# First attention's norm weights applied by ScalarE and VectorE, and a straight-line expert stage with GpSimd finishing the output rows

**Trace summary.** The page is one execution under the profiler, slowest core; times in us unless marked ns, Lnnn a source line. Parts: engine busy times, 40 slices in busy tenths (PEclk is TensorE's granted clock), DMA queues, the critical chain, the costliest instruction groups (busy, mean ns, idle before and its releaser), DMA issues.

```text
span 677.3 us, 18188 instructions
## 1 busy us (share of the span) xinstructions
PE 584.1 (86%) x5605; PEld 453.8 (67%) x5606; DVE 415.9 (61%) x1163; ACT 381.4 (56%) x1114; POOL 420.5 (62%) x522
## 2 busy tenths in 40 slices
PE   2588999999999999999799999898998679888883
PEld 2367777777787777777545766666766548777772
DVE  0465666667766666666127878888988635555552
ACT  1256666666676676667516776575766415444440
POOL 5556767787667777784265767598996652333332
PEclk9979999999999999999999999899999969999997
DMA  4040655444445556990000000000000132222220
GB/s 171 18 154 17 264 165 161 129 135 127 120 145 163 163 163 179 289 276 12 1 0 2 1 4 2 9 18 33 18 33 26 57 102 71 69 67 60 65 59 8
DMA packets 46326, 60.27 MB, mean 89 GB/s; under 512 B 2612, under 2 KB 41783, under 8 KB 45760
## 3 DMA queue, kind: packets, MB, share of 16 engines
q1 hardware_dynamic: 43488, 53.26, 27.0%
q0 software_dynamic: 2784, 6.32, 2.7%
HBM read 18.26 MB, written 41.77 MB: 89 GB/s over the span
## 4 chain that ended last, share of the span: by engine, by line
PE 33%; POOL 22%; issue 17%; DVE 17%; DVEq 6%; ACT 1%; DMA 1%; POOLq 0%; SPq 0%; ACTq 0%
POOL kvn L506 7%; DVEq L387 4%; PE bank L1321 4%; DVE rs L860 4%; PE bank L1169 3%; PE bank L1307 3%; PE bank L1351 3%; PE bank L1297 3%; POOL kvn L513 3%; POOL pr L532 3%; POOL sc L498 2%; POOL kk_all L526 2%; PE bank L1219 2%; PE bank L1209 2%; PE bank L1200 2%
## 5 line engine op out<-in xcount | busy, mean ns | idle before, releaser
L532 POOL TENSOR_TENSOR pr<-pr,rsum 128x512 f32<-128x512 f32 x64 | 66.6, 1041 | 72.4 <-DVE rsum L868 72.4
L1169 PE MATMUL bank<-kvT,pw 128*128 128x256 f32 x384 | 101.6, 390 | 2.3 <-ACT qbd_all L671 1.4
L845 DVE TENSOR_REDUCE nmax<-bank 128x4 f32<-128x512 f32 x64 | 41.3, 686 | 100.4 <-PE bank L1200 100.4
L663 ACT ACTIVATE pr<-bank,nmax 128x128 f32<-128x128 f32 x256 | 91.2, 389 | 2.3 <-DVE nmax L845 2.3
L860 DVE TENSOR_TENSOR rs<-bank,cst 32x512 f32<-32x512 f32 x128 | 87.9, 687 | 2.3
L642 POOL DMA_INDIRECT out<-qbd_all,ids x39 | 38.3, 983 | 77.8 <-DVE qbd_all L1118 75.1
L682 ACT ACTIVATE prT<-bank 128x512 f32<-128x512 f32 x64 | 38.2, 597 | 73.9 <-PE bank L1209 73.9
L1169 PEld LDWEIGHTS bank<-kvT,pw 128*128 128x128 f32 x384 | 70.0, 196 | 11.7 <-ACT qbd_all L671 2.3
L1219 PE MATMUL bank<-prT,kvu 128*128 128x256 f32 x256 | 71.5, 402 | 3.5 <-ACT prT L682 3.5
L1228 PE MATMUL bank<-wvo,uT 128*128 128x128 f32 x512 | 65.7, 281 | 2.2 <-ACT uT L691 2.2
L1228 PEld LDWEIGHTS bank<-wvo,uT 128*128 128x128 f32 x512 | 59.6, 191 | 11.8 <-ACT uT L691 11.8
(11 more groups left out here) (144 smaller groups left out, 1302.7 us busy)
## 6 DMA issues: line engine op xcount, KB each, us to landing
sorted_rows<-fillb SPq DMA_DIRECT2D x14, 2441.5 KB, 11.5
kvraw<-kv_rows SPq DMA_DIRECT2D x16, 256.0 KB, 3.0
qbd_all<-sorted_rows SPq DMA_DIRECT2D x27, 128.5 KB, 2.1
x<-x_tiles SPq DMA_DIRECT2D x1, 2048.0 KB, 8.0
w1s<-moe_w SPq DMA_DIRECT2D x1, 2048.0 KB, 9.0
w2s<-moe_w SPq DMA_DIRECT2D x1, 2048.0 KB, 13.3
kk_all<-sorted_rows SPq DMA_DIRECT2D x12, 128.5 KB, 2.1
rowb<-rows SPq DMA_DIRECT2D x1, 1024.0 KB, 7.3
```

The costliest lines, as they stand in the source:

```text
L532: pool.tensor_tensor(pv, pv, rsum[q][:, 0:PAIRS].rearrange("p (a k) -> p a k", k=1) .to_broadcast([P, PAIRS, P]), ALU.mult).then_inc(p_nor ...
L663: last = act.activation(pr[q][:, p * P:(p + 1) * P], bS[q][:, p * P:(p + 1) * P], ACT.Exp, bias=nmax[q][:, p:p + 1], accum_out=esum[q][:, ...
L845: dve.tensor_reduce(nmax[q][:, 0:PAIRS], bS[q][:].rearrange("p (a k) -> p a k", a=PAIRS), AX.X, ALU.max, negate=True).then_inc(max_done, 1)
L1169: last = pe.matmul(out[:, a * GB * S:(a + 1) * GB * S], w[:, p * P:(p + 1) * P], kv.rearrange("p (b k) -> p b k", b=GB)[:, :, first:first ...
```

**Starting point.**

| what | value |
|---|---|
| time, median of 3 (lowest to highest) | 681.65 us (680.64 to 682.62) |
| profiled execution, its own time | 679.08 us |
| its span in the trace | 677.3 us |
| PE busy | 584.1 us (86%) |
| POOL busy | 420.5 us (62%) |
| DVE busy | 415.9 us (61%) |
| ACT busy | 381.4 us (56%) |
| chain that ended last, by engine | PE 33%, POOL 22%, issue 17%, DVE 17%, DVEq 6% |
| POOL multiply of `pr`, L532, x64 | 66.6 us busy, mean 1041 ns |
| POOL indirect store of a block, L642, x39 | 38.3 us busy, mean 983 ns |

**Task.**

```python
def layer_norm(x, g, b):
    mu = jnp.mean(x, axis=-1, keepdims=True)
    var = jnp.var(x, axis=-1, keepdims=True)
    return (x - mu) * jax.lax.rsqrt(var + EPS) * g + b

# first attention: x = ctx_1024, latents = norm(x) (norm without weights)
xn = layer_norm(x, gamma_x, beta_x)
ln = layer_norm(latents, gamma_l, beta_l)
q = (ln @ Wq).reshape(b, m, h, d)
k_x, v_x = split(xn @ Wkv)
k_l, v_l = split(ln @ Wkv)
k_x = rope_rotate_k(k_x)
attn = softmax(q * scale @ concatenate([k_x, k_l]).T)
x = x + (attn @ concatenate([v_x, v_l])) @ Wo
...
# second block, after its attention: x = x + o @ wo + bo
idx = jnp.argmax(hn2 @ gate_w + gate_b, axis=-1)
mid = jax.nn.relu(jnp.einsum('th,ehf->etf', hn2, w1) + b1[:, None, :])
y = jnp.einsum('etf,efh->eth', mid, w2) + b2[:, None, :]
return x + y[idx, jnp.arange(hn2.shape[0])].reshape(b, s, h)
```

**Patch.** In the first attention POOL no longer multiplies by the norm's weights or adds the offsets. ACT applies them as scale and bias per partition in the copy of the transposed rows (two instructions of half the columns instead of one), and DVE in the copy of the plain rows (a multiply and an add instead of one copy); POOL's order within a slot changes, and the statistics are taken a group earlier relative to their use. In the third stage the loops of all engines are written out, the experts' numbers are loaded once per block and engine, and the copy of the row ids and the residual add go from DVE to POOL. The column vectors are loaded earlier.

```diff
-K_N = K_MB1 + E * FC
+K_X = K_MB1 + E * FC
+K_N = K_X + 4
...
-            with eng.Fori(first, ITER - 1) as i:
+            with eng.Fori(first, ITER - 2) as i:
                 for j in range(UN):
                     slot(i, j)
-            for i in range(ITER - 1, ITER + 1):
+            for i in range(ITER - 2, ITER + 1):
                 for j in range(UN):
                     slot(i, j)
...
-        def blocks_pipeline(eng, slot):
-
-            for n in range(-2, 4):
-                slot(n, n % 2)
-            with eng.Fori(2, (BLOCKS - 1) // 2) as i:
-                slot(2 * i, 0)
-                slot(2 * i + 1, 1)
-            for n in range(2 * ((BLOCKS - 1) // 2), BLOCKS + 4):
+        def blocks_pipeline(slot):
+
+            for n in range(-1, BLOCKS + 1):
                 slot(n, n % 2)
...
             load_kv(0, 0)
+            sp.dma_start(colv[:], cols).then_inc(cols_in, 16)
             load_kv(1, 1)
...
             sp.dma_start(x1[:], x_tiles).then_inc(x_in, 16)
-            sp.dma_start(colv[:], cols).then_inc(ffn_in, 16)
             sp.dma_start(fw[:], ffn_w).then_inc(ffn_in, 16)
...
-            with sp.Fori(1, BLOCKS // NR) as i:
-                for r in range(NR):
-                    load_rows(NR * i + r, r)
-            for n in range(NR * (BLOCKS // NR), BLOCKS):
+            for n in range(NR, BLOCKS):
                 load_rows(n, n % NR)
...
-            def ln_gain(g, par):
-                pool.wait_ge(z_ready, g + 1)
-                z = kvn[par].rearrange("p (b d) -> p b d", b=GB)
-                pool.tensor_tensor(z, z, lng.rearrange("p (b d) -> p b d", b=1).to_broadcast([P, GB, D]),
-                                   ALU.mult).then_inc(zg_own, 1)
-
-            def ln_offset(g, par):
-                pool.wait_ge(zg_own, g + 1)
-                z = kvn[par].rearrange("p (b d) -> p b d", b=GB)
-                pool.tensor_tensor(z, z, lnb.rearrange("p (b d) -> p b d", b=1).to_broadcast([P, GB, D]),
-                                   ALU.add).then_inc(kvn_ready, 1)
-
             def rope_add(m, g, par, v):
                 pool.wait_ge(rope_mul, m + 1)
                 if v == 0:
@@ -534,17 +515,17 @@
 
             def slot(i, j):
                 s, g, jj = UN * i + j, 2 * i + j // GB, j % GB
-                if jj == 2 and valid(g + 2, GROUPS):
-                    ln_gain(g + 2, j // GB)
-                if j % 2 == 1 and valid(g + 1, GROUPS):
-                    rope_add(2 * (g + 1) + jj // 2, g + 1, (j // GB + 1) % 2, jj // 2)
+                even, m, np_ = j % 2 == 0, 2 * (g + 1) + jj // 2, (j // GB + 1) % 2
+                if jj == 0 and valid(g + 2, GROUPS):
+                    ln_scale(g + 2, j // GB)
+                if jj == 3 and valid(g + 1, GROUPS):
+                    rope_add(m, g + 1, np_, 1)
                 if valid(s, B):
                     normalise(s, j % 2)
-                if jj == 1 and valid(g + 2, GROUPS):
-                    ln_scale(g + 2, j // GB)
+                if jj == 0 and valid(g + 2, GROUPS):
                     ln_apply(g + 2, j // GB)
-                if jj == 2 and valid(g + 2, GROUPS):
-                    ln_offset(g + 2, j // GB)
+                if jj == 1 and valid(g + 1, GROUPS):
+                    rope_add(m, g + 1, np_, 0)
 
             pipeline(pool, slot)
...
+            def result_rows(n, q, r):
+
+                pool.wait_ge(hr_in[r], 16 * (n // NR + 1))
+                wait(pool, out_sent[q], 16 * (n // 2))
+                pool.tensor_copy(ids[q][:], hr[r][:, 2 * D:ROW]).then_inc(m_ids, 1)
+                pool.wait_ge(m_yb, n + 1)
+                pool.tensor_tensor(ys[q], yb[q], hr[r][:, D:2 * D], ALU.add).then_inc(m_y, 1)
+
             for n in range(BLOCKS):
+                result_rows(n, n % 2, n % NR)
                 pool.wait_ge(m_y, n + 1)
                 pool.wait_ge(m_ids, n + 1)
...
+            act.wait_ge(cols_in, 16)
...
-                act.activation(kvT[par][:], bX[:], ACT.Copy).then_inc(kvT_ready, 1)
+                for h in range(2):
+                    col = K_X + 2 * h
+                    last = act.activation(kvT[par].rearrange("p (b h k) -> p b h k", b=GB, h=2)[:, :, h, :],
+                                          bX[:].rearrange("p (b h k) -> p b h k", b=GB, h=2)[:, :, h, :],
+                                          ACT.Identity, scale=colv[:, col:col + 1], bias=colv[:, col + 1:col + 2])
+                last.then_inc(kvT_ready, 1)
...
+            of = {}
+
             def slot3(n, q):
                 if valid(n + 1, BLOCKS):
-                    e1 = expert(act, n + 1)
-                    w1_copy(n + 1, 1 - q, e1)
+                    of[n + 1] = expert(act, n + 1)
+                    w1_copy(n + 1, 1 - q, of[n + 1])
                 if valid(n, BLOCKS):
-                    e0 = expert(act, n)
-                    relu_half(n, q, e0)
-            blocks_pipeline(act, slot3)
+                    relu_half(n, q, of[n])
+            blocks_pipeline(slot3)
...
             def kvu_copy(g, par):
-                dve.wait_ge(kvn_ready, g + 1)
+                dve.wait_ge(z_ready, g + 1)
                 wait(dve, u_psum, GB * (g - 1))
-                dve.tensor_copy(kvu[par][:], kvn[par][:]).then_inc(kvu_ready, 1)
+                apart(dve)
+                rows = "p (b d) -> p b d"
+                z, u = kvn[par].rearrange(rows, b=GB), kvu[par].rearrange(rows, b=GB)
+                dve.tensor_tensor(u, z, lng.rearrange(rows, b=1).to_broadcast([P, GB, D]),
+                                  ALU.mult).then_inc(kvg_own, 1)
+                dve.wait_ge(kvg_own, g + 1)
+                dve.tensor_tensor(u, u, lnb.rearrange(rows, b=1).to_broadcast([P, GB, D]),
+                                  ALU.add).then_inc(kvu_ready, 1)
...
+            ln_stats(0, 0)
+            dve.wait_ge(ln_rows, 4)
+            dve.wait_ge(cols_in, 16)
...
-                if jj == 1 and valid(g + 2, GROUPS):
-                    ln_stats(g + 2, par)
+                if jj == 3 and valid(g + 3, GROUPS):
+                    g_half[0] = i + 1 + par
+                    ln_stats(g + 3, (par + 1) % 2)
...
-            def result(n, q, r, e):
+            def result(n, q, e):
                 dve.wait_ge(m_2_psum, n + 1)
                 wait(dve, m_y, n - 1)
                 dve.tensor_tensor(yb[q], bk[5 + q][:, 0:D], rowb[:, bass.ds(e * D + R_MB2 * D, D)],
                                   ALU.add).then_inc(m_yb, 1)
-                dve.wait_ge(m_yb, n + 1)
-                sent = n // 2 if isinstance(n, int) else n_half[0]
-                wait(dve, out_sent[q], 16 * sent)
-                dve.tensor_copy(ids[q][:], hr[r][:, 2 * D:ROW]).then_inc(m_ids, 1)
-                dve.tensor_tensor(ys[q], yb[q], hr[r][:, D:2 * D], ALU.add).then_inc(m_y, 1)
-
-            n_half = [None]
-
-            def slot3(n, k):
-
-                e1 = expert(dve, n) if valid(n, BLOCKS) else None
-                e2 = expert(dve, n - 1) if valid(n - 1, BLOCKS) else None
+
+            of = {0: expert(dve, 0)}
+
+            def slot3(n, q):
+
                 if valid(n + 1, BLOCKS):
-                    hT_copy(n + 1, (k + 1) % 2)
+                    hT_copy(n + 1, 1 - q)
                 if valid(n, BLOCKS):
-                    relu_half(n, k % 2, e1)
+                    relu_half(n, q, of[n])
                 if valid(n - 1, BLOCKS):
-                    result(n - 1, (k - 1) % 2, (k - 1) % NR, e2)
-
-            for n in range(-2, NR):
-                slot3(n, n % NR)
-            with dve.Fori(1, (BLOCKS - 1) // NR) as i:
-                for k in range(NR):
-                    n_half[0] = 3 * i + (k - 1) // 2
-                    slot3(NR * i + k, k)
-            for n in range(NR * ((BLOCKS - 1) // NR), BLOCKS + 4):
-                slot3(n, n % NR)
+                    result(n - 1, 1 - q, of[n - 1])
+                if n >= 0 and valid(n + 1, BLOCKS):
+                    of[n + 1] = expert(dve, n + 1)
+
+            blocks_pipeline(slot3)
...
             def kv_transposes(g, par):
-                pe.wait_ge(kvn_ready, g + 1)
+                pe.wait_ge(z_ready, g + 1)
                 wait(pe, kvT_ready, g)
                 for b in range(GB):
                     last = pe.transpose(bX[:, b * P:(b + 1) * P], group(kvn[par], b), ident)
...
-            def slot3(n, k):
+            def slot3(n, q):
                 if valid(n + 1, BLOCKS):
-                    rows_transpose(n + 1, (k + 1) % NR)
+                    rows_transpose(n + 1, (n + 1) % NR)
                 if valid(n, BLOCKS):
-                    layer1(n, k % 2)
+                    layer1(n, q)
                 if valid(n - 1, BLOCKS):
-                    e1 = expert(pe, n - 1)
-                    layer2(n - 1, (k - 1) % 2, e1)
-
-            for n in range(-2, NR):
-                slot3(n, n % NR)
-            with pe.Fori(1, (BLOCKS - 1) // NR) as i:
-                for k in range(NR):
```

(31 more changed lines are left out.)

**Estimate beforehand.** PE was taken to bound the first stage and DVE's chain the third, where PE would bind after the change. The sum was 681.65 - 10 - 2 - 13 = 657 us, with a range of 647 to 669 us.

**Outcome.** The edit cost 1.1% of the run time.

The changed kernel takes 690.99 us (689.92 to 692.02, 4 runs) against 682.13 us for the kernel before in the same comparison: a recorded ratio of 1.0106, interval 1.0078 to 1.0135 (the two medians alone give 1.013). It is slower by about 1%; 657 us was forecast. The profiled execution took 691.74 us, with a span of 689.9 us. Executions of one kernel differ: seven of the kernel before had spans of 678.7 to 687.2 us at mean granted clocks of 0.973 to 0.957, and each trace shows one execution.

The account below looks back on a forecast made before the run.

Parts of the forecast that it names:

- PE is the engine to feed in the first attention, and can win back only its idle time: First stage: PE, busy 46.39 of 50 us at full clock, gains only from its idle time.
- Taking two passes of 1.27 us from POOL shortens PE's wait for the softmax multiply; 12 us gained: First stage: two thirds of PE's 15.8 us wait, 0.7 us in 14 groups, 10 us, plus 2 us for first groups.
- the 2 for the first groups: First stage: the first groups fill the pipeline through the same passes, put at 2 us more saved.
- DVE and ACT take the replacements beside PE: First stage: DVE and ACT, busy 31.51 and 34.28 of 50 us, take POOL's removed work beside PE.
- The other way round: Strongest opposing case, first and third stages: delayed softmax rows and starved queues, time near 690 us; chance of slower 0.03.
- a delayed reciprocal: First stage, opposing case: DVE's longer kvu copy ahead of a reciprocal holds up softmax rows by some 1 us a group.
- a starved third stage: Third stage, opposing case: straight-line code starves the queues by 0.5 us a block.
- The third stage gains 13 us: Third stage: 0.35 us saved in each of 38 blocks, 13 us.
- DVE's chain falls from 2.81 us a block: Third stage: halving expert-number loading and moving ids and residual leaves DVE near 2.2 us a block.
- PE binds near 2.45: Third stage: PE then binds, 2.3 us a block back to back, about 2.45 us with hand-overs.
- The second stage stays: Second stage: stays as it is, with no term in the sum.

**Why the prediction was wrong.**

**Main cause.** The change made each group of the first attention wait for a buffer. POOL normalises the rows of the group after next into the buffer that DVE still has to read for the values' plain rows. Before, POOL did it after the second softmax multiply of a group, and never waited for DVE there. The change moved it ahead of that multiply. It also made DVE's work until the buffer is released longer (a copy of 0.43 us became a multiply and an add, 1.4 us; only the multiply reads the buffer, but the add gives the signal), and that work comes at the end of a row of other DVE work. POOL stood still 2.72 us a group (35.3 us between 60 and 340 us), then worked 3.13 us, and PE waited 2.2 us a group for its softmax rows, where it had waited 1.2. The first attention took 359.2 us instead of 341.9. With DVE's multiply and add moved to the start of the slot, ahead of the row maxima, and everything else of the change kept, PE has no idle time from 200 to 250 us, the first attention ends at 317.3 us and the kernel takes 648.92 us, 0.951 of before.

Point by point:

- *PE is the engine to feed in the first attention, and can win back only its idle time.* Right in the main. With DVE's work moved ahead PE is busy 50.00 of 50 us; over the whole first attention its idle time fell from 47.5 us before to 27.1, and its busy time from 294.4 to 290.2. That is a gain of 24.6 us, twice the 12 forecast.
- *Taking two passes of 1.27 us from POOL shortens PE's wait for the softmax multiply; 12 us gained.* This is the step that failed. The passes did go: POOL is busy 27.82 instead of 35.83 us from 200 to 250 us. But POOL's order, and what it waited for, set the end. The prediction subtracted busy time and put the wait of the moved normalising for its buffer at nothing. PE's wait grew from 15.8 to 28.9 us between 60 and 340 us, and the stage lost 17.3 us where 12 were to be gained. With POOL's order alone put back PE's wait for POOL was gone and the kernel took 670.61 us, so shorter POOL work can end that wait, once nothing new holds POOL up. Two smaller slips: of the two passes only one, at 164.97 us, stood ahead of the multiply that PE waited for (at 166.20 us in the trace of before; the other follows at 167.20), and of the 12 us the 2 for the first groups rested on no row.
- *DVE and ACT take the replacements beside PE.* Wrong in its place, not in its amount. DVE has the time (32.78 of 50 us busy from 200 to 250 us after), but its `kvu` came late for both that wait for it, POOL and PE. With DVE's two passes as one copy (the values then lack weights and offsets) the first attention ended at 341.7 us: 0.95 us less DVE work in a group gave back 17.5 us. Of that, 12.3 us are idle time of PE and 5.2 busy time: the stretches of lower clock that the changed kernel has here were gone. With POOL's order put back PE waited 1.10 us a group for `kvu` instead (16.1 us between 60 and 340 us).
- *The other way round was priced as a delayed reciprocal, 1 us a group, and a starved third stage.* The reciprocal of a group's second unit did come later, by the 1.4 us of DVE's work on `kvu`, but nothing waited for it: it was ready at 183.40 us, while POOL was busy with the norm to 186.7 us. The third stage did not starve. The right rival was the wait for the buffer.
- *The third stage gains 13 us: DVE's chain falls from 2.81 us a block, PE binds near 2.45.* The size was right: 122.1 us became 110.3, and with this stage alone in the kernel before 109.1, 672.42 us in all. From 600 to 640 us 275 matmuls are 16.2 blocks of 2.47 us. The binding engine was named wrongly for part of it, as far as the chain shows; PE, busy 35.33 of these 40 us, is not far from binding too. From 616.85 to 624.05 us the chain is POOL's alone, 2.40 us a block, of which the store takes 1.0 us and its two new operations 0.6; in other stretches it is the landing of the output stores (54.3% of the chain from 590 to 625 us). POOL, with 13.74 of 40 us busy before, has 25.86 in the same window after.
- *The second stage stays.* Its instructions did, its time did not: 220.4 us against 213.3, at a mean granted clock of 0.92 against 0.96. The traced second stages, the same in all kernels, line up by clock: 213.3 us at 0.96 (twice), 214.8 at 0.95, 218.3 at 0.93, 220.4 at 0.92. PE's busy time grew by 7.5 us, from 195.31 to 202.84, with the same instructions. So the 7.1 us are PE at the lower of its levels for longer. Why this stage gets that clock was not settled, and it isn't the kernel alone: six executions of the kernel before with the new third stage had spans of 664.3 to 673.7 us at mean clocks of 0.973 to 0.957, while the changed kernel had 0.955 to 0.958 in all four. It is no fixed cost of the new third stage, since the trace with that stage alone has 213.3 us. The first stage's loss of 17.3 us is more than the third stage's gain of 11.8 by itself, so the kernel is slower without the second stage's clock also, by 5.5 us of the 12.6 between the traces.

**What to carry to other kernels.**

When work moves within an engine's program, list for each moved operation what it waits for, its buffer's last reader too, and put that reader's end time from the trace beside the new start; the sum of busy times does not show it. Taking work off an engine pays only if what its consumers wait for comes earlier. Work that frees a buffer belongs in the first idle gap of its engine, here the 2 us in which DVE waited for the scores. Its signal belongs on the last instruction that reads the buffer, here the multiply and not the add 0.7 us later; what that alone is worth was not measured.

**What the runs showed of the hardware.**

A DVE add of 128x512 with both inputs in SBUF took 0.69 us in the changed kernel, while POOL waited, and 1.64 us with POOL's order put back, beside a POOL add of the same size, which itself took 1.69 us instead of 1.27. That made a short operation long just where PE waited for it.

PE's clock fell after a wait: from 187 to 191 us in the changed kernel, around and behind the end of the 2.22 us wait, the mean granted clock is 0.59, between the levels of 1.2 and 2.4 GHz, and four projection matmuls there, from 188.89 us, have 1.71 us of the chain instead of 0.87. The first attention had three such stretches that the kernel before had not. Not every such wait had one behind it: PE waits 2.2 us in each group, and from 200 to 250 us the clock is 1.00. The Trainium skill, TensorE: Matmul & The Clock Gate, section "What's actually happening", says that idleness of the array brings back the lower clock; this trace agrees, with the clock of 1.00 from 170 to 187 us and 0.59 behind the wait.

In both windows below the columns are the window, its length, the busy time of PE, PEld, DVE, ACT and POOL, the granted clock, the DMA share and GB/s.

```profile
187.00:191.00 4.00, 3.23 (x10) 2.79 (x11) 0.37 (x1) 2.00 (x9) 1.94 (x2) 0.59 0.81 249
170.00:187.00 17.00, 15.32 (x145) 12.44 (x143) 12.42 (x29) 11.68 (x40) 9.13 (x11) 1.00 0.43 121
```
